# First attention: two heads in the 128 rows, products in row halves, masks on VectorE and GpSimd, one list for both batches

### What is the reference?

```python
x = x + attn_a(layernorm(x))          # then ffn, attn_b, ffn, each with its layernorm
# attn_a
q = (x @ Wq).reshape(B, T, 16, 16);  k = x @ Wk;  v = x @ Wv      # B, T = 2, 1024
scores = einsum('bihd,bjd->bhij', q, k) / 4
scores = where(j <= i, scores, -inf)
out = einsum('bhij,bjd->bihd', softmax(scores), v).reshape(B, T, 256)
return out @ Wo + bo
```

### What was edited?

- A head now takes 64 contraction rows (high, high, low, and two rows for the maximum), so two heads are transposed together into the 128 rows: head 2p+hh lies in rows 64·hh to 64·hh+63. Keys stand twice, once in each half. A product reads one half of the rows; the two halves write to different PSUM banks.
- The maximum no longer has its own padded tile `qm`: it is written into columns 48 and 49 of `qpad`, and a second transpose replaces `qTa`.
- No mask matmuls. Where a block meets the diagonal, VectorE adds the mask while it takes the maximum (`tensor_tensor_reduce`, one head per instruction); for the transposed scores GpSimd puts zeros into the exponentials (`affine_select` on 2 x 128 columns).
- Padding of the queries goes from VectorE to GpSimd.
- Both batches form one list of eight units with one set of tiles per batch where needed. The second batch's projection stands in unit 3, the first batch's output in unit 4; layernorm statistics are spread over the list.
- The low parts of the down weights return in four pieces, all of them after attention A (before, only the second half did).

```diff
-    plan = maxima(0)
-    for q in range(1, QUADS + 1):
-        items = maxima(q) if q < QUADS else []
+    times = [0.1 + 2 * w / 960 for w in widths]
+    plan = project(0) + maxima(0)
+    for u in range(UNITS):
+        items = maxima(u + 1) if u + 1 < UNITS else []
+        late = []
+        if u % QUADS == QUADS - 1 and u + 1 < UNITS:
+            items = project(u // QUADS + 1) + items
+        if u % QUADS == 0 and u:
+            late = output(u // QUADS - 1, 0) + output(u // QUADS - 1, 1)
...
 # GpSimd
+                elif kind == "P":
...
+                    qs = qkv[:, b, :, q * 64:(q + 1) * 64].rearrange("p t (h d) -> p t h d", h=4)
+                    qp = qpad[:, u % 2, :, :, :]
+                    pool.tensor_copy(qp[:, :, :, 0:DA], qs).then_inc(sem("q_high"), 1)
+                    pool.tensor_copy(qp[:, :, :, DA:2 * DA], qs)
+                    pool.tensor_tensor(qp[:, :, :, 48:50], zero, zero, ALU.subtract)
+                    pool.wait_ge(sem("q_high"), u + 1)
+                    pool.tensor_tensor(qp[:, :, :, 32:48], qs, qp[:, :, :, 0:DA].bitcast(F32), ALU.subtract)\
+                        .then_inc(sem("q_pad"), 1)
+                elif item in MASKED:
+                    u, n = args
+                    step, v = divmod(n, 2)
+                    pool.wait_ge(sem("exp"), u * EXPS + n + 1)
+                    near = prob[:, step % 2, 2 * v:2 * v + 2, 0:P]
+                    pool.affine_select(out=near, in_=near, compare_op=ALU.is_ge, fill=0.0, base=0,
+                                       pattern=[[0, 2], [1, P]], channel_multiplier=-1).then_inc(sem("masked"), 1)
...
 # ScalarE
-                        for h in range(4):
-                            last = act.activation(qTa[0:32, q % 2, h, n * C:(n + 1) * C], TP[0][32 * h:32 * h + 32, :], ACT.Copy)
+                elif kind == "R":
+                    u, half, p = args
+                    act.wait_ge(sem("q_tp"), TURNED[item])
+                    copy(qTa[:, u % 2, p, half * C:(half + 1) * C], TP[0], "q_ready")
...
 # VectorE
-                        dve.tensor_reduce(nmax[:, i, half, h0:h0 + nh],
-                                          ps[:, 1 + n % 2, 0:nh * w].rearrange("p (h k) -> p h k", h=nh),
-                                          AX.X, ALU.max, negate=True).then_inc(sem("maxed"), 1)
+                    if not diag:
+                        h = 2 * pairs[0] + hh
+                        dve.tensor_reduce(nmax[:, u % 2, i, half, h:h + 1], bank[:, 0:w], AX.X, ALU.max, negate=True)\
+                           .then_inc(sem("maxed"), 1)
+                    for k, p in enumerate(pairs if diag else ()):
+                        h, step = 2 * p + hh, MAXED[item] - len(pairs) + k
+                        if step >= 2:
+                            dve.wait_ge(sem("maxed"), step - 1)
+                        dve.tensor_tensor_reduce(dump[step % 2][:, 0:w], bank[:, k * w:(k + 1) * w], causal[:, C - w:],
+                                                 -1.0, 3.0e38, ALU.add, ALU.min,
+                                                 nmax[:, u % 2, i, half, h:h + 1]).then_inc(sem("maxed"), 1)
...
 # TensorE
-                        for h in range(h0, h0 + nh):
-                            bk = ps[:, 1 + n % 2, (h - h0) * w:(h - h0 + 1) * w]
-                            diag = half * C + w == (i + 1) * P
-                            last = pe.matmul(bk, qTa[:, q % 2, h, i * P:(i + 1) * P], kTa[:, half * C:half * C + w],
-                                             start=True, stop=True)
-                            if diag:
-                                last = pe.matmul(bk[:, w - P:w], identb[:, :], causal[:, :],
-                                                 start=False, stop=True, skip_group_check=True)
+                    hs = slice(HALF * hh, HALF * (hh + 1))
...
+                    for k, p in enumerate(pairs):
+                        last = pe.matmul(o[:, k * w:(k + 1) * w], qTa[hs, u % 2, p, i * P:(i + 1) * P],
+                                         kTa[hs, u // QUADS, half * C:half * C + w], start=True, stop=True)
...
-                            last = pe.matmul(bk, kTa[:, j * P:(j + 1) * P], qTa[:, q % 2, 2 * v + h, cc * C + w0:(cc + 1) * C],
-                                             start=True, stop=True)
-                            if j >= CT * cc:
-                                last = pe.matmul(bk[:, 0:P], identb[:, :], causalT[:, :], start=False, stop=True,
-                                                 skip_group_check=True)
+                    for hh in range(2):
+                        o = bank(3 + 2 * v + hh, "exp", u * EXPS + n + 1)
+                        hs = slice(HALF * hh, HALF * (hh + 1))
+                        last = pe.matmul(o[:, 0:C - w0], kTa[hs, u // QUADS, j * P:(j + 1) * P],
+                                         qTa[hs, u % 2, v, cc * C + w0:(cc + 1) * C], start=True, stop=True)
```

More of the change, by code:

```diff
@@ L50 @@
 RSQRT_SEED = float(0x5F3759DF)
-POOL_CONST = 12
+POOL_CONST = 8
 STEPS = CT + TB
 EXPS = 2 * STEPS
[L55 to L62, removed]
-def attention_plan():
-    def maxima(q):
-        items = [("T", q, 0), ("T", q, 1)] if q == 0 else []
+MAXES = []
@@ new lines, with max_width, project, maxima @@
+for i in range(TB):
+    for half in range(i // CT + 1):
+        w = min(C, (i + 1) * P - half * C)
+        MAXES += [(i, half, hh, pairs) for pairs in ([(0, 1)] if 2 * w <= C else [(0,), (1,)]) for hh in range(2)]
+def max_width(n):
+    i, half, hh, pairs = MAXES[n]
+    w = min(C, (i + 1) * P - half * C)
+    return w, half * C + w == (i + 1) * P
+MAX_STEPS = [len(m[3]) if max_width(n)[1] else 1 for n, m in enumerate(MAXES)]
+UNITS = B * QUADS
+R1_AT, LEAD = 4, 1.0
+def attention_plan():
+    def project(b):
+        items = []
+        for a in range(2):
+            items += [("L", b, a)] if b == 0 else []
+            items += [("N", b, a), ("X", b, a)] + [("Q", b, a, t) for t in range(CT)]
+        return items + [("B", b), ("KP", b), ("P", b * QUADS), ("K", b, 0), ("K", b, 1)]
+    def maxima(u):
+        items = [("T", u, 0)] if u % QUADS == 0 else []
@@ L76, in maxima @@
         for i in range(TB):
-            if 1 <= i < TB - 1:
-                items.append(("T", q, i + 1))
-            units = [("M", q, n) for n, m in enumerate(MAXES) if m[0] == i]
+            if i % 2 == 0 and i < TB - 2:
+                items.append(("T", u, i // 2 + 1))
+            units = [("M", u, n) for n, m in enumerate(MAXES) if m[0] == i]
             if i == CT:
[L81 to L87, removed]
+                units[2:2] = [("R", u, 0, 0), ("R", u, 0, 1)] + ([("P", u + 1)] if u % QUADS == 0 else [])
@@ L88, in maxima @@
+            if i == TB - 1 and u % QUADS < QUADS - 1:
+                units.insert(4, ("T", u + 1, 0))
             items += units
-            if i in (CT - 1, TB - 1):
-                items.append(("F", q, i // CT))
-        return items
-    plan = maxima(0)
-    for q in range(1, QUADS + 1):
-        items = maxima(q) if q < QUADS else []
-        widths = [C - P * max(0, step - CT * (step >= CT) - CT * (step >= CT)) for step in range(STEPS) for v in range(2)]
-        units, done = sum(i[0] == "M" for i in items), 0
+            if i % CT == CT - 1:
+                items.append(("F", u, i // CT))
@@ new lines, in maxima, with output, cost @@
+        return items
+    def output(b, a):
+        return [("A", b, a, 0), ("A", b, a, 1)] + [("Y", b, a, t) for t in range(CT)]
+    def cost(item):
+        if item[0] == "M":
+            w, diag = max_width(item[2])
+            return MAX_STEPS[item[2]] * (0.14 + w / 960) if diag else 0.65
+        return {"N": 1.7, "X": 1.6, "Q": 0.5, "KP": 1.2, "K": 0.6, "F": 0.6}.get(item[0], 0.2)
+    widths = [C - P * max(0, step - CT * (step >= CT) - CT * (step >= CT)) for step in range(STEPS) for v in range(2)]
@@ new lines, in attention_plan, with counts @@
+        assert not late
+        plan += [("V", u, STEPS - 1), ("C", u, 1)]
+    plan.append(("O", UNITS - 1, 1))
+    return plan + output(B - 1, 0) + output(B - 1, 1)
+PLAN = attention_plan()
+def counts(of):
+    total, at = 0, {}
+    for item in PLAN:
+        if of(item):
+            total += of(item)
+            at[item] = total
+    return at
+TURNED = counts(lambda i: i[0] in "TR")
+MAXED = counts(lambda i: MAX_STEPS[i[2]] if i[0] == "M" else 0)
+MASKED = counts(lambda i: i[0] == "S" and (i[2] // 2 < CT or i[2] // 2 >= 2 * CT))
@@ L470, in _ @@
+            pool.memset(vpad[:, :, :, :], 0.0).then_inc(sem("pads"), 1)
             pool.wait_ge(sem("wdl_kept"), 16)
             pool.memset(kpad[:, :, :], 0.0).then_inc(sem("pads"), 1)
[L472 to L480, removed]
+            pool.wait_ge(sem("pads"), 3)
@@ L924, in _ @@
-            base += 2 * PER_B
+            for item in PLAN:
+                kind, args = item[0], item[1:]
+                if kind == "L":
+                    b, a = args
+                    if b == 2:
```

(180 more changed lines are left out.)

368 lines of the change are left out of this document (102 added, 266 removed).

### What does the profiler show before the change?

One profiled execution on the slowest core, in us unless ns is written; L12 is line 12 of the kernel. 1 busy time (PEld: TensorE's weight loads), 2 busy tenths in 40 slices (PEclk: granted clock), 3 DMA queues, 4 the chain that ended last, 5 costly groups with the idle time before them and its releaser, 6 DMA issues.

```text
span 1731.0 us, 28592 instructions
## 1 busy us (share of the span) xinstructions
PE 1561.9 (90%) x8970; PEld 1219.4 (70%) x8970; DVE 1096.5 (63%) x2931; ACT 890.0 (51%) x1923; POOL 78.3 (5%) x70
## 2 busy tenths in 40 slices
PE   3338999789999899999889999999998998999998
PEld 3235555465554788888767777778787777888887
DVE  7967666357664454355588878877887885333333
ACT  5522666535666232332267767777776774323322
POOL 3330000010000100002300000000000000000000
PEclk9555999968999999999989999999999999999999
DMA  6440000000000400000000000000000004000000
GB/s 221 161 198 0 2 1 2 2 2 1 1 1 1 161 1 1 0 0 0 12 1 1 1 2 1 1 1 1 1 0 1 1 1 195 1 13 12 0 12 12
DMA packets 19968, 44.40 MB, mean 26 GB/s; under 512 B 7552, under 2 KB 17408, under 8 KB 18304
## 3 DMA queue, kind: packets, MB, share of 16 engines
q1 hardware_dynamic: 19840, 42.96, 6.7%
HBM read 27.23 MB, written 15.73 MB: 25 GB/s over the span
## 4 chain that ended last, share of the span: by engine, by line
PE 68%; DVE 17%; issue 9%; ACT 5%; DVEq 1%; POOL 0%; ACTq 0%; POOLq 0%
PE ps L1224 9%; PE ps L1226 9%; PE ps L1225 9%; PE ps L1287 5%; PE ps L1303 4%; PE ps L1316 4%; PE ps L1171 4%; PE ps L1488 4%; PE ps L1381 3%; PE ps L1380 3%; PE ps L1378 3%; PE ps L1461 3%; ACT prb L686 3%; DVE nmax L887 2%; PE ps L1452 2%
## 5 line engine op out<-in xcount | busy, mean ns | idle before, releaser
L887 DVE TENSOR_REDUCE nmax<-ps 128x1 f32<-128x512 f32 (+3 forms) x304 | 192.6, 660 | 102.2 <-PE ps L1290 68.7
L960 DVE TENSOR_TENSOR prod<-gel,ps 128x512 f32<-128x512 f32 x128 | 88.0, 687 | 209.1 <-PE ps L1226 207.6
L591 ACT ACTIVATE prob<-ps 128x1024 f32<-128x1024 f32 (+1 forms) x192 | 152.0, 812 | 96.4 <-PE ps L1306 68.8
L519 ACT ACTIVATE inh<-prod 128x512 fp32r<-128x512 f32 x128 | 80.8, 631 | 218.5 <-DVE prod L960 218.5
L1287 PE MATMUL ps<-kTa,qTa 128*128 128x512 f32 (+3 forms) x384 | 162.1, 471 | 9.1 <-DVE nmax L887 6.0
L686 ACT ACTIVATE prb<-prb,nmb 128x192 f32<-128x192 f32 x256 | 113.3, 444 | 109.9 <-DVE nmb L1121 109.9
L620 ACT ACTIVATE gel<-ps 128x512 f32<-128x512 f32 x128 | 76.3, 596 | 158.8 <-PE ps L1226 158.7
L963 DVE TENSOR_TENSOR inl<-prod,inh 128x512 fp32r<-128x512 f32 x128 | 92.6, 723 | 89.3 <-ACT inh L519 89.3
L1381 PE MATMUL ps<-wdh,inh 128*128 128x256 f32 x512 | 144.8, 283 | 0.0
L1380 PE MATMUL ps<-wdl,inh 128*128 128x256 f32 x512 | 144.7, 283 | 0.0
L1378 PE MATMUL ps<-wdh,inl 128*128 128x256 f32 x512 | 144.4, 282 | 0.0
(11 more groups left out here) (228 smaller groups left out, 3622.9 us busy)
## 6 DMA issues: line engine op xcount, KB each, us to landing
wb_keep<-wTs SPq DMA_DIRECT2D x1, 5120.0 KB, 19.2
wTb<-wb_keep SPq DMA_DIRECT2D x1, 5120.0 KB, 18.3
wqr<-L_attn_b_wq SPq DMA_DIRECT2D x1, 2048.0 KB, 11.1
wor<-L_attn_b_wo SPq DMA_DIRECT2D x1, 2048.0 KB, 14.7
X<-L_attn_a_x SPq DMA_DIRECT2D x1, 2048.0 KB, 10.3
wd_keep<-wdl SPq DMA_DIRECT2D x1, 2048.0 KB, 6.3
wd_keep<-wdh SPq DMA_DIRECT2D x1, 2048.0 KB, 10.8
wlow_keep<-wgl SPq DMA_DIRECT2D x1, 2048.0 KB, 15.2
```

The source lines that it names most:

```text
L591: act.activation(prob[:, step % 2, 2 * v:2 * v + 2, 0:w], ps[:, 3 + 2 * v:5 + 2 * v, 0:w], ACT.Exp)\
L887: dve.tensor_reduce(nmax[:, i, half, h0:h0 + nh], ps[:, 1 + n % 2, 0:nh * w].rearrange("p (h k) -> p h k", h=nh), AX.X, ALU.max, negate=Tr ...
```

### What were the times without the change?

| | |
|---|---|
| time, median of 3 | 1739.66 us (1737.29 to 1740.16) |
| the profiled execution, its own time | 1732.75 us |
| its span | 1731.0 us |
| mean granted TensorE clock | 0.943 |
| busy: PE / PEld / DVE / ACT / POOL | 1561.9 / 1219.4 / 1096.5 / 890.0 / 78.3 us |

### What was predicted before the run?

VectorE was taken to bound the first attention at 32 us per quad; 26, 224, 26 and 20 made 296 us against 410. With a little taken off, 105 us saved: 1635 us, range 1585 to 1710.

### Did it help?

Slower: a run takes 4.3% more time than it did.

| | before | after |
|---|---|---|
| time, median | 1738.47 us (1736.07 to 1740.16) | 1812.94 us (1807.27 to 1818.45) |
| ratio | | 1.0429, 95% interval 1.039 to 1.0468 |
| span of the profiled execution | 1731.0 us | 1808.3 us |
| mean granted TensorE clock | 0.943 | 0.865 |
| instructions | 28592 | 27300 |

The account below looks back on a forecast made before the run.

Parts of the forecast that it names:

- That leaves some 22 us, below VectorE: First attention, per quad of heads: TensorE's work falls from about 43 us to some 22, below VectorE's 24.1 us of reducing.
- 12 us of overlapping products: First attention, per quad: two products in separate 64-row halves overlap, taking about 12 of their 26 us off TensorE.
- The sum: From 150 us: first maxima 26, seven quads 224, last quad 26, second batch's work and first output 20: 296 us against 410.
- The opposite way: First attention: less active TensorE keeps clock 0.56, 22 us become 44 per quad, near 1760 us; slower given 0.13.
- A quad takes 36 to 38 us and only the seam is gained, about 1670 us: First attention, if the halves don't overlap: 36 to 38 us per quad, time about 1670 us; no separate chance given.
- The mask matmuls: First attention, removed from TensorE: 64 mask matmuls per quad at roughly 0.1 us each.
- The seam between the batches: At 330 to 420 us before, mean clock 0.75; the forecast mixes second batch's norms, projections and first output in for 20 us.
- VectorE's 32 us: First attention, per quad: VectorE bounds with 24.1 us, about 2 for split maxima, 3 for finishing and outputs, 3 of gaps.
- GpSimd gets masks and padding; I expect most of it hidden: First attention: GpSimd's added masks and padding mostly hidden; a little taken off the gain for masks between exponential and value product.

### Why was the prediction wrong?

The prediction was 1635 us, faster by 104; measured were 1812.94 us, slower by 74.

**Main cause: the products in half rows let TensorE's clock fall.** In stretches where both kinds of score product run (those for the row maxima and the transposed ones), the granted clock was 0.54 to 0.63, against 1.00 before. With the products reading all 128 rows and everything else as in the changed kernel (no overlap possible) the clock over the attention was 0.92 and the kernel took 1743.77 us; with 72 rows, the same instructions in the same order, 0.59 and 1847.97 us. That is 104 us for nothing but the rows in use. From 1743.77 us the 104 us of the clock and 41 us more for the half-row form (with both products in the same half 1889.44 us), less 76 us that the overlap gives back, lead to the measured 1812.94 us. The Trainium skill, page "TensorE: Matmul & The Clock Gate", part 1, says that the throttled clock is the default state and that activity releases it; the traces agree, and they add that the rows of the array count: in the kernel before with its products in 72 rows, TensorE was busy 30.00 us of 30.00 and stayed at half clock, where the kernel before had full clock from 172 us on. There the clock recovered later, and the loss was about 40 us. In the changed kernel it hardly recovers until the last quad. TensorE also waits more in it (busy 84 to 86% in these stretches, before 98%), but waiting alone does not bring the clock down: with 128 rows TensorE was busy only 82% of the time at 0.92, with 72 rows 90% at 0.59. Whether waits add to the loss once the rows are few was not tested.

**The step that failed: "That leaves some 22 us, below VectorE".** This was TensorE's work per quad once masks, half of the transposes and 12 us of overlapping products are taken off. The sum took every duration from rows at full clock and then emptied the array. The opposite way was named, with the low clock of the stretch where maxima run alone (0.56) as its sign, 1760 us as its time, and too small a chance (slower was given 0.13). Its mechanism is what happened, though it put the low clock down to a less active TensorE, and the runs put it down to the rows that its products read. Its size was off: a quad took 54 to 62 us, not 44, because at half clock TensorE is again what everybody waits for (ScalarE's exponentials 212.1 us, before 68.8) and because the work was not as small as reckoned.

**That products in two halves overlap was right, its size was not.** The sum took off 12 us per quad at full clock, which would be 24 at half clock. With all products in the same half, so that none overlap, the kernel took 1889.44 us, 76 us more, or under 10 us for each of the eight quads at a clock of 0.56 to 0.63. The pairs of transposed scores overlap; the maxima's products save little (159.0 us busy against 184.6). And the net of using halves at all is negative: 1812.94 against 1743.77 us with full rows and no overlap.

**"A quad takes 36 to 38 us and only the seam is gained, about 1670 us" was wrong as well.** That was the forecast for halves that don't overlap, at full clock. The changed kernel with its products in all 128 rows is such a kernel: a quad of it took 46 to 50 us against 43.7 before, the first product of the feed-forward came at 581.6 us against 578.9, and the kernel took 1743.77 us. Its clock was not quite that of before (0.87 to 1.00 from 180 to 300 us, before 1.00), so a part of this may still be clock. Three terms were mis-sized:

- The mask matmuls were put at 6.4 us per quad. Left out of the kernel before, alone, they give 1705.56 us, 32 us less over the kernel; a quad fell by 3.5 us.
- The seam between the batches: from the output of quad 2 to that of quad 4 it was 145.2 us before. The sum's terms, two quads of 37 and 20 for the work mixed in, make 94, a gain of 51 us. With 128 rows it was 126.3: 19 us gained, and 2 us lost in the changed kernel at its low clock.
- TensorE's waits for other engines had no term of their own. With 128 rows it is idle for 71 of 395 us, before for 28, and waits 36 us for VectorE's maxima, before 3.3. Giving VectorE the old, faster maxima takes 4 us off the time, leaving out GpSimd's masks with their wait 8 us. The remainder may lie in the order of the list or in the shared bank of the transposes (11.3 us of waits for ScalarE's copies, before 1.2); this was not taken apart and stays open.

**VectorE did not bound by its work.** The sum had a quad end with VectorE's 32 us. Between 165 and 560 us VectorE was busy for 202.71 of 395 us, less than before (235.23). TensorE waits longer for its maxima all the same, 47.1 us between 165 and 600 us against 3.3.

**"GpSimd gets masks and padding; I expect most of it hidden"** was nearly right: TensorE waited 3.9 us for the masks between 165 and 630 us, and in the version with 128 rows 8 us were gained by leaving them out. Not foreseen was that a GpSimd instruction can hold up VectorE, for which TensorE then waited 5.93 us (last part).

### What carries over to other kernels?

Before making a full TensorE lighter, ask whether it will still hold its clock: splitting the contraction into row halves speaks against it, and the price (104 us here) can exceed the overlap (76 us). Test it by widening the same products to all rows, or narrowing them, and looking at the granted clock; that costs one edit. Take work off first where the array stays full and the order stays: leaving out the mask matmuls alone, with nothing in their place, took 32 us off the kernel before.

### What did the runs show of the hardware that was not expected?

- **GpSimd can hold up VectorE for a whole instruction.** After, the bias addition on GpSimd now falls beside VectorE's scaling of the keys. Timeline, start and duration:

```profile
357.33 5.43 DVE L912 TENSOR_SCALAR kpad<-qkv 128x128 fp32r<-128x128 f32 x4 [6.30 <-issue]
...
357.82 4.50 POOL L523 TENSOR_TENSOR X<-X,bob 128x2048 f32<-128x2048 f32 x1
...
364.29 1.97 PE L1218 MATMUL ps<-ident,kpad 128*128 128x128 f32 x8 [5.93 <-DVE vpad L917]
```

  Four instructions took 5.43 us together, the longest of them 4.55 us; before, each took 0.22 us. TensorE waited 5.93 us behind them. The Trainium skill, page "SBUF — State Buffer", section "SBUF: two separate sides", says that the two engines share a pair of ports as an exclusive lock, the loser fully blocked, when VectorE's instruction is in a two-port mode or has two SBUF inputs. The trace agrees with such a lock (4.55 us beside 4.50 us of GpSimd's instruction); it doesn't show the mode of VectorE's.
- **Busy is not full.** TensorE at 30.00 of 30.00 us busy was held at half clock when its products used 72 rows.
- **Unchanged code became 7.9 us slower.** Attention B, a loop, took 544.0 us before and 551.9 after (551.4 with full rows). The windows show it in three stretches about 140 us apart, in which TensorE was busy 28.87 to 29.85 of 35 us against 31.09 to 31.36 in the like stretches before, with a mean traffic of 4 GB/s against 2. It is not the clock or the change of attention A as such: the changed kernel with one full product added to each pair took 543.4 us there, and the one with 128 rows and no GpSimd masks 543.3. One trace of each was kept; the cause stays open.
